# A hand-written order of the engines' work at both ends of a pipelined transformer layer

**Profile.** The page is one execution under the profiler, slowest core; times in us unless marked ns, Lnnn a source line. Parts: engine busy times, 40 slices in busy tenths (PEclk is TensorE's granted clock), DMA queues, the critical chain, the costliest instruction groups (busy, mean ns, idle before and its releaser), DMA issues.

```text
span 317.2 us, 7398 instructions
## 1 busy us (share of the span) xinstructions
PE 289.5 (91%) x2093; PEld 227.6 (72%) x2093; DVE 245.3 (77%) x945; ACT 161.6 (51%) x374; POOL 86.9 (27%) x191
## 2 busy tenths in 40 slices
PE   6893989999999999997999999997999999998690
PEld 4472767878878777876778777876778777886590
DVE  0478677888898888848899888858899888896553
ACT  2215274646556555645566555644566555655430
POOL 2002222133232323213232322223232322242211
PEclk9999899999999999999999999999999999999988
DMA  6211111020030303030030303030030301010101
GB/s 174 92 66 36 33 34 35 0 79 24 18 85 2 100 2 99 3 101 0 8 92 0 100 0 99 1 100 1 2 98 0 100 0 33 1 34 2 33 17 52
DMA packets 20669, 13.96 MB, mean 44 GB/s; under 512 B 1440, under 2 KB 18336, under 8 KB 20640
## 3 DMA queue, kind: packets, MB, share of 16 engines
q1 hardware_dynamic: 20208, 13.58, 14.6%
q10 hardware_dynamic: 432, 0.07, 0.1%
HBM read 9.45 MB, written 4.19 MB: 43 GB/s over the span
## 4 chain that ended last, share of the span: by engine, by line
PE 69%; DVE 11%; issue 8%; ACT 6%; POOL 3%; DMA 1%; POOLq 0%; DVEq 0%; SPq 0%; ACTq 0%
PE bank_y L726 20%; PE bank_h L718 16%; PE bank_o L767 11%; PE bank_s L746 9%; PE bank_a L733 4%; DVE g_sb L542 3%; ACT rootT L418 3%; PE bank_b L814 3%; PE bank_a L738 2%; DVE stats L570 2%; PE bank_b L738 2%; DMA xT<-XT 1%; PE bank_b L836 1%; ACT probsT L361 1%; DVE neg_max L558 1%
## 5 line engine op out<-in xcount | busy, mean ns | idle before, releaser
L726 PE MATMUL bank_y<-down_sb,r 128*128 128x128 f32 x768 | 105.0, 281 | 0.0
L726 PEld LDWEIGHTS bank_y<-down_sb,r 128*128 128x128 f32 x768 | 95.7, 193 | 12.1 <-issue 7.2
L718 PE MATMUL bank_h<-x1T,up_parts 128*128 128x512 f16 x288 | 78.2, 381 | 2.2 <-DVE g_sb L542 0.7
L373 ACT ACTIVATE r<-g_sb 128x512 f32<-128x512 f32 x96 | 60.2, 627 | 30.2 <-PE bank_y L726 23.3
L542 DVE SCALAR_TENSOR_TENSOR g_sb<-bank_h,rootT 128x512 f32<-128x512 f32 x64 | 42.1, 679 | 15.8 <-ACT rootT L418 15.3
L746 PE MATMUL bank_s<-xT,wT 128*128 128x512 f32 (+3 forms) x120 | 44.8, 458 | 3.6 <-ACT probsT L361 3.6
L767 PEld LDWEIGHTS bank_o<-vn,probsT 128*128 128x128 f32 x320 | 39.5, 198 | 8.2 <-issue 6.2
L767 PE MATMUL bank_o<-vn,probsT 128*128 128x128 f32 x320 | 40.0, 282 | 1.7 <-POOL vn L323 1.4
L361 ACT ACTIVATE probsT<-bank_s,shift 128x512 f32<-128x512 f32 (+3 forms) x60 | 31.9, 535 | 18.3 <-DVE shift L564 18.3
L718 PEld LDWEIGHTS bank_h<-x1T,up_parts 128*128 128x128 f16 x288 | 27.0, 99 | 18.9 <-DVE g_sb L542 5.8
L323 POOL TENSOR_TENSOR vn<-v_sb,prob_inv 128x512 f32<-128x512 f32 x15 | 16.3, 1088 | 84.5 <-DVE prob_inv L646 84.5
(11 more groups left out here) (112 smaller groups left out, 377.7 us busy)
## 6 DMA issues: line engine op xcount, KB each, us to landing
xT<-XT SPq DMA_DIRECT2D x16, 256.0 KB, 2.9
x_sb<-X SPq DMA_DIRECT2D x16, 256.0 KB, 3.2
out<-z_out SPq DMA_DIRECT2D x16, 256.0 KB, 2.3
up_sb<-up SPq DMA_DIRECT2D x1, 384.0 KB, 4.6
down_sb<-down SPq DMA_DIRECT2D x1, 384.0 KB, 5.4
wq_sb<-Wq SPq DMA_DIRECT2D x1, 64.0 KB, 2.2
wk_sb<-Wk SPq DMA_DIRECT2D x1, 64.0 KB, 2.3
bvr<-bv ACTq DMA_DIRECT2D x1, 64.0 KB, 3.3
```

Of the source, the lines that this page charges most:

```text
L373: act.activation(r2[b % 3][:], g_sb[b % 2][:], ACT.Square).then_inc(r2_set, 1)
L718: last = pe.matmul(bank_h[b % 2][:], up_parts[:, w, b], x1T[par][:, x], start=(n == 0), stop=(n == 2))
L726: last = pe.matmul(bank_y[:, t * E:(t + 1) * E], r2[b % 3][:, t * P:(t + 1) * P], down_sb[:, b], start=(b == 0 and t == 0), stop=(b == NB ...
```

**Starting point.**

| What | Value |
|---|---|
| time, median of 3 runs | 319.32 us (318.94 to 319.77) |
| profiled execution | 319.07 us, its span 317.2 us |
| TensorE (PE) busy | 289.5 us (91%) |
| VectorE (DVE), ScalarE (ACT), GpSimd (POOL) busy | 245.3, 161.6 and 86.9 us |
| PE busy in 24 to 32 us, in 32 to 40 us | 2.98 and 7.70 of 8 us |
| PE busy in 80 to 120 us, in 120 to 160 us | 39.71 and 38.00 of 40 us |
| PE busy in 280 to 290, 290 to 300 and 300 to 310 us | 8.46, 8.21 and 8.80 of 10 us |
| start of the projection in step 3, 4 and 15 | 48.40, 65.77 and 260.93 us |
| router's root of sequence 0 in SBUF (ACT rootT ends) | 43.89 us |
| attention of sequence 0 and 1 on PE | 18.33 us for 2.50 us, 31.30 us for 3.95 us |

**Computes.**

```python
q, k, v = x @ Wq.T + bq, x @ Wk.T + bk, x @ Wv.T + bv
s = where(j > i, -inf, q @ k.T / sqrt(128))
x = layernorm(x + softmax(s, axis=-2) @ v)          # softmax over the queries
# grouped router: sigmoid(x @ gate.T) + bias, the better of 2 groups of 4 experts, best 2 experts in it
w = 2.5 * scores_of_those_2 / (their sum + 1e-20)
routed = sum_e w_e * down_e @ relu(up_e @ x)**2       # 8 experts, 64 wide
shared = shared_down @ relu(shared_up @ x)**2         # 256 wide
x = layernorm(x + routed + shared)
```

**Change tried.** Each engine has its own list of operations for steps 0 to 3 and for steps 16 to 18; the operations themselves and their waits on data stay. In the loop the order stays but for the router's operation 6, which moves on VectorE from the head of a step to the end of the step before. In the opening, TensorE runs more filler matmuls (18, 4, 7 and 20 in place of 14 and 20, none of them before the second attention any more). In steps 16 to 18 the up blocks 4 and 5 of the last two sequences write the score banks, which no scores use by then. The first rows `xT[0]` are loaded from ScalarE's queue, and SyncE waits for them before it sends the gate and up weights. The diff is cut to its core; VectorE's, ScalarE's and GpSimd's lists are shown in part, TensorE's whole.

```diff
...
+        def score_bank(q, j):
+            return bank_h[j % 2] if j >= 2 and is_one_of(q, 0, 1) else bank_s[j % 2]
+        def up_bank(q, b):
+            return bank_s[b % 2] if b >= 4 and is_one_of(q, SEQ - 2, SEQ - 1) else bank_h[b % 2]
...
             sp.dma_start(wq_sb[:], Wq).then_inc(scores_in, 16)
             sp.dma_start(wk_sb[:], Wk).then_inc(scores_in, 16)
-            sp.dma_start(xT[0][:], XT[0]).then_inc(xT_in[0], 16)
             sp.dma_start(wvr[:, 0:E], WvT).then_inc(values_in, 16)
+            sp.wait_ge(xT_in[0], 16)
             sp.dma_start(gate_sb[:], gateT).then_inc(ups_in, 16)
             sp.dma_start(up_sb[:], up).then_inc(ups_in, 16)
...
         def _(act):
+            act.dma_start(xT[0][:], XT[0]).then_inc(xT_in[0], 16)
             act.dma_start(bk_sb[:], column(bk)).then_inc(biases_in, 16)
...
+            keep_projection(s[0])
+            exponentials(s[0], 0)
+            exponentials(s[0], 1)
+            exponentials(s[0], 2)
+            exponentials(s[0], 3)
+            keep_projection(s[1])
+            high_parts()
+            exponentials(s[1], 0)
+            keep_projection(s[2])
+            exponentials(s[1], 1)
+            exponentials(s[1], 2)
+            keep_x1T_high(s[0])
+            exponentials(s[1], 3)
+            gate_exponential(s[0])
+            shared_relu(s[0], 0)
...
+            square(s[SEQ - 3], 3)
+            gate_exponential(s[SEQ - 2])
+            square(s[SEQ - 3], 4)
+            shared_relu(s[SEQ - 2], 0)
+            square(s[SEQ - 3], 5)
+            shared_relu(s[SEQ - 2], 1)
+            square(s[SEQ - 2], 0)
+            square(s[SEQ - 2], 1)
+            guess_root(s[SEQ - 2])
+            spread_root(s[SEQ - 2])
+            keep_x1T_high(s[SEQ - 1])
+            keep_rootT(s[SEQ - 2])
+            gate_exponential(s[SEQ - 1])
+            square(s[SEQ - 2], 2)
+            square(s[SEQ - 2], 3)
+            square(s[SEQ - 2], 4)
+            square(s[SEQ - 2], 5)
...
+            reduce_largest()
+            key_max(s[0], 0)
+            key_max(s[0], 1)
+            keep_values(s[0], 0)
+            key_shift(s[0], 0)
+            key_shift(s[0], 1)
+            key_max(s[0], 2)
+            keep_values(s[0], 1)
+            key_shift(s[0], 2)
+            key_max(s[0], 3)
+            key_shift(s[0], 3)
+            invert_sums(s[0])
+            scale_first_values()
+            keep_values(s[1], 0)
+            split_gate()
+            attended(s[0])
+            y_sums(s[0])
+            key_max(s[1], 0)
...
+            key_max(s[2], 0)
+            route_link(s[0], 0)
+            route_link(s[0], 1)
+            route_link(s[0], 2)
+            route_link(s[0], 3)
+            route_link(s[0], 4)
+            route_link(s[0], 5)
+            route_link(s[0], 6)
+            keep_values(s[2], 0)
+            key_max(s[2], 1)
+            route_link(s[0], 8)
+            route_link(s[0], 9)
...
+            route_link(s[SEQ - 2], 8)
+            y_sums(s[SEQ - 1])
+            y_statistics(s[SEQ - 1])
+            route_link(s[SEQ - 2], 9)
+            route_link(s[SEQ - 2], 10)
+            route_link(s[SEQ - 2], 11)
+            route_link(s[SEQ - 2], 12)
+            route_end(s[SEQ - 2])
+            normalise_y(s[SEQ - 1])
+            add_experts(s[SEQ - 3])
+            z_sums(s[SEQ - 3])
+            z_statistics(s[SEQ - 3])
+            keep_x1T_low(s[SEQ - 1])
+            gated(s[SEQ - 2], 2)
+            gated(s[SEQ - 2], 3)
+            route_link(s[SEQ - 1], 0)
+            route_link(s[SEQ - 1], 1)
+            route_link(s[SEQ - 1], 2)
+            route_link(s[SEQ - 1], 3)
+            route_link(s[SEQ - 1], 4)
+            route_link(s[SEQ - 1], 5)
...
-                pe.matmul(bank_y[:, 0:P], warm16[:], warm16[:], start=True, stop=True)
+            def keep_warm(n):
+                for _ in range(n):
+                    pe.matmul(bank_o[:, 0:P], warm16[:], warm16[:], start=True, stop=True)
+            keep_warm(18)
             pe.wait_ge(scores_in, 16 * 2)
             pe.matmul(bank_a[:, 0:E], wk_sb[:], wq_sb[:], start=True, stop=True).then_inc(setup_made, 1)
...
             pe.matmul(bank_b[:, 1:2], wk_sb[:], bq_sb[:], start=True, stop=True)
             pe.matmul(bank_b[:, 2:3], bq_wide[:], bk_sb[:], start=True, stop=True).then_inc(setup_made, 1)
+            keep_warm(4)
             pe.wait_ge(setup_kept, 1)
...
+            def up_block(q, b):
+                if b == 0 and is_one_of(q, 0):
+                    pe.wait_ge(parts_set, PARTS)
+                    pe.wait_ge(experts_in, 16 * 2)
+                if b >= 4 and is_one_of(q, SEQ - 2):
+                    after(pe, exp_done, NT, q.k, 2 * NT)
+                elif b >= 4 and is_one_of(q, SEQ - 1):
+                    after_gated(pe, q, b - NB)
+                elif b < 2 and is_one_of(q, SEQ - 1):
+                    after_gated(pe, q, b - 4)
+                else:
+                    after_gated(pe, q, b - 2)
                 for n, (w, x) in enumerate(PRODUCTS):
-                    last = pe.matmul(bank_h[b % 2][:], up_parts[:, w, b], x1T[par][:, x], start=(n == 0), stop=(n == 2))
+                    last = pe.matmul(up_bank(q, b)[:], up_parts[:, w, b], x1T[q.par][:, x], start=(n == 0), stop=(n == 2))
                 last.then_inc(h_made, 1)
...
+            keep_warm(7)
+            project(s[0])
+            keep_warm(20)
+            turn_largest()
+            scores(s[0], 0)
+            scores(s[0], 1)
+            values(s[0], 0)
+            scores(s[0], 2)
+            scores(s[0], 3)
+            values(s[0], 1)
+            spread_largest()
+            project(s[1])
+            values(s[1], 0)
+            attend(s[0])
+            values(s[1], 1)
+            scores(s[1], 0)
+            scores(s[1], 1)
+            scores(s[1], 2)
+            scores(s[1], 3)
+            project(s[2])
+            values(s[2], 0)
+            turn_x1(s[0])
+            scores(s[2], 0)
+            gate_logits(s[0])
+            scores(s[2], 1)
+            up_block(s[0], 0)
+            attend(s[1])
+            values(s[2], 1)
+            project(s[3])
+            up_block(s[0], 1)
+            down_block(s[0], 0)
+            up_block(s[0], 2)
+            scores(s[2], 2)
+            scores(s[2], 3)
+            up_block(s[0], 3)
+            turn_root(s[0])
+            down_block(s[0], 1)
+            turn_x1(s[1])
+            values(s[3], 0)
+            scores(s[3], 0)
+            up_block(s[0], 4)
+            gate_logits(s[1])
+            attend(s[2])
+            values(s[3], 1)
+            up_block(s[0], 5)
+            scores(s[3], 1)
+            up_block(s[1], 0)
+            down_block(s[0], 2)
+            scores(s[3], 2)
+            down_block(s[0], 3)
+            down_block(s[0], 4)
+            up_block(s[1], 1)
+            down_block(s[0], 5)
+            scores(s[3], 3)
+            up_block(s[1], 2)
+            turn_x1(s[2])
+            up_block(s[1], 3)
+            turn_root(s[1])
+            down_block(s[1], 0)
+            down_block(s[1], 1)
+            up_block(s[1], 4)
+            down_block(s[1], 2)
+            gate_logits(s[2])
+            up_block(s[1], 5)
+            with pe.Fori(1, SEQ // 4) as turn:
+                for n in range(4):
+                    step(seq(turn, n), seq(turn, n - 1), seq(turn, n - 2), seq(turn, n - 3))
+            attend(s[SEQ - 1])
+            down_block(s[SEQ - 3], 3)
+            up_block(s[SEQ - 2], 0)
+            down_block(s[SEQ - 3], 4)
+            up_block(s[SEQ - 2], 1)
+            up_block(s[SEQ - 2], 2)
+            down_block(s[SEQ - 3], 5)
+            up_block(s[SEQ - 2], 3)
+            turn_x1(s[SEQ - 1])
+            down_block(s[SEQ - 2], 0)
+            turn_root(s[SEQ - 2])
+            up_block(s[SEQ - 2], 4)
+            gate_logits(s[SEQ - 1])
+            up_block(s[SEQ - 2], 5)
+            up_block(s[SEQ - 1], 0)
+            down_block(s[SEQ - 2], 1)
+            up_block(s[SEQ - 1], 1)
+            down_block(s[SEQ - 2], 2)
+            down_block(s[SEQ - 2], 3)
+            down_block(s[SEQ - 2], 4)
+            down_block(s[SEQ - 2], 5)
+            up_block(s[SEQ - 1], 2)
+            up_block(s[SEQ - 1], 3)
+            up_block(s[SEQ - 1], 4)
+            turn_root(s[SEQ - 1])
+            down_block(s[SEQ - 1], 0)
+            down_block(s[SEQ - 1], 1)
+            up_block(s[SEQ - 1], 5)
+            down_block(s[SEQ - 1], 2)
+            down_block(s[SEQ - 1], 3)
+            down_block(s[SEQ - 1], 4)
+            down_block(s[SEQ - 1], 5)
...
```

More of the change, by code:

```diff
@@ L12 @@
+from collections import namedtuple
 from contextlib import ExitStack
@@ L228, in _, with load, store @@
             sp.dma_start(x_sb[1][:], tokens(X, 1)).then_inc(x_in[1], 16)
[L230 to L245, removed]
-            for k in range(4):
[L248 to L253, removed]
+            def load(q):
+                after(sp, s_made, NT, q.k - 2, NT)
```

(256 more changed lines are left out.)

528 lines of the change are left out of this document (253 added, 275 removed).

**Outcome.** Faster: a run takes 4.6% less time than it did.

| | before | after |
|---|---|---|
| time | 319.13 us median (318.61 to 319.77) | 304.5 us median (304.11 to 304.65) |
| ratio after to before | | 0.9539 (95%: 0.9518 to 0.9559) |
| span of the profiled execution | 317.2 us | 302.7 us |
| start of the projection in step 4 | 65.77 us | 57.68 us |
| from there to the projection in step 15 | 195.16 us | 193.54 us |

What follows compares the result with a forecast made beforehand. The prediction took TensorE to set the loop's pace at 17.37 us per step, leaving gains only at the two ends: 319.3 - 7 (opening) - 4 (end) = 308.3 us, range 304 to 313 us.

Steps and rivals of the forecast that it cites:

- Opening, 7 us forecast: Up to step 4's start at 65.77 us: ready matmuls fill TensorE's waits, under half of about 16 us regained, 7 us.
- One microsecond of it: Within the opening's 7 us: 1 us was to come from earlier first rows.
- The rival of the slow clock: Opening, second attention 3.96 instead of 2.23 us: gain mostly clock, so fillers alone win 4 us or more; no chance given.
- Loop: "its twelve steps should take what they took": Loop from step 4: work and nearly its order unchanged, TensorE sets 17.37 us per step, so no time change.
- End, 4 us forecast: After step 15: up blocks ahead of the last router's chain in free banks take back 4 of 5.3 us.
- The feared way to the other side: Fixed lists at both ends: one operation waits for a late one, stalling everything behind, about 321 us; slower given 0.03.

**Why the prediction was right, and where its terms were off.**

The prediction said 308.3 us (304 to 313), as 7 us from the opening and 4 us from the end; the kernel takes 304.5 us. **The main cause is as forecast: TensorE sets the pace of the loop, and in the opening and at the end it stood idle behind chains over the other engines; the new lists put other sequences' ready matmuls into these holes.** With the old opening alone put back the kernel took 312.65 us, with the old end alone 309.24 us, and the traces have 8.09 us less up to step 4 and 4.73 us less from step 15 to the last down block, with 1.62 us more from the loop between. Most of the 3.8 us by which the forecast was too high lie in these three terms: 1.09 in the opening, 1.62 in the loop, 0.73 at the end.

- **Opening, 7 us forecast, 8.09 measured.** The mechanism held. The four steps need about 43.5 us of TensorE by the pieces of a loop step, and they had taken 59.2 us from the first projection; I gave the new order less than half of the excess, too little. TensorE is now busy 6.75 instead of 2.98 of the 8 us from 24 to 32, and the root of sequence 0 is in SBUF at 38.85 us (38.27 + 0.58) instead of 43.89; I had said about 37. Over all traces step 4 starts at 65.48 to 65.77 us with the old opening as it was and at 56.61 to 57.68 with the new one. Order, fillers and loads were put back together; how much of the gain is the order alone is not shown beyond what the load and the clock account for below.
- **One microsecond of it was to come from loading the first rows earlier. This step failed, its sign was wrong.** The first projection started at 7.85 instead of 6.55 us. The rows were no longer late, but two things stood ahead of the projection. The two score weights, which must come first, landed 3.0 and 3.2 us after their issue, 2.2 and 2.3 before; and eleven of the new fillers took 1.20 us between the work on these weights and the projection. With the rows put back on SyncE's queue the projection started at 7.08 us, against 7.69 to 7.85 in the four traces with the moved load, so the load cost 0.6 to 0.8 us instead of bringing 1. That step 4 then started 1.15 us earlier (56.53 against 57.68) has a second cause: the 20 fillers behind the projection took 1.71 instead of 2.10 us, and 1.19 to 2.10 in the four traces with the moved load; why they scatter is open, for the granted clock reads 1.00 at both ends of that range. The Trainium skill ("DMA: Bandwidth & Descriptors", Issuing engines are not separate DMA queues) says that transfers issued by different engines run on the same 16 DMA engines and interleave, and that issuing from several saves only the issue time. The landing times here agree.
- **The rival of the slow clock** was only hinted at, by the second attention's 3.96 us. Before, the granted clock was 0.94 and 0.85 of 2.4 GHz in the stretches from 24 to 32 and 32 to 40 us, that is, partly at the 1.2 GHz level, after TensorE had stood idle for 2.8 and 1.4 us. Fillers in that hole of the old kernel brought the attention to 2.50 us and step 4 forward by 1.38 us. The clock alone is therefore about a sixth of the opening's gain. (The 20 fillers of the old opening stood ahead of the first attention, at 16.70 us; ahead of the second there were none.)
- **Loop: "its twelve steps should take what they took". This step failed by 1.62 us.** I had seen the one operation that moved in the loop, and gave it no price because VectorE has slack in a step. It has none at a turn end, where the loop goes back to its head: there VectorE works nothing from the end of one turn to the first operation of the next, 3.81 us from start to start before (138.29 to 142.10) and 3.17 after (130.20 to 133.37). What follows (norm, score maxima, shifts, exponentials) comes late, and TensorE waited 1.64 us at the first turn end and 3.2 us at both. With the operation ahead of the gap it waits 0.86 and 1.6 us. Put back to the head of the step, it cost 1.35 us in the loop, and the kernel took 305.91 us; the 0.27 us left are within the loop's scatter from trace to trace. The Trainium skill ("Runtime: NRT & Kernel Launch", Instruction fetch mechanics) says that a taken branch to instructions that are not at hand makes the engine fetch them by DMA before it goes on. The trace fits in part: the gap begins at the turn's branch, and a packet of the instruction queue moves in it. But with the data transfers held out of it, that packet moved alone and took about 0.4 us (0.9% of the 16 engines' time in 3 us), and 3.01 of 3.17 us of the gap stayed. That the fetch is what fills the gap is argued, not shown. Why the gap is mostly longer when the moved operation heads the turn (3.46 to 3.81 us in three kernels, against 2.99 to 3.47 in five) is open too.
- **End, 4 us forecast, 4.73 measured.** The two waits for the root (1.37 and 2.69 us) are gone, and with them the slow matmuls behind the second: the last root's transpose and the down block after it took 1.11 and 1.91 us before, 0.66 and 1.06 in the run of the old kernel with fillers in its first hole, whose clock held and whose end took 48.02 us instead of 48.77: the clock is the small part here too. In the kernel before, six down blocks were still to come behind that transpose, not the four of the prediction, with two up blocks between them; now it is six and one. TensorE takes 26.85 us for steps 16 to 18 now, near the 26.1 us that I had reckoned as the least. The score banks are what makes the order possible: without them the kernel took 311.05 us and the end 49.01 us, since TensorE then waited 1.50, 2.35 and 0.61 us for gated blocks.
- **The feared way to the other side, one late operation that holds up a fixed list (321 us), did not come.** The first scores stand behind the weights' maximum, whose load is held back, but VectorE had it at 9.66 us (8.72 + 0.94), and TensorE went from its fillers to its transpose at 11.59 us without a wait. The fillers themselves are in the way: what the scores read from ScalarE had been ready at 10.45 us (9.76 + 0.69). Whether fewer fillers would do was not tried.

**What to carry to other kernels.**

Where one engine is full in the steady loop, its holes at the two ends are worth a list of their own: sum the engine's work there at the loop's rate, compare it with the stretch it takes, and move ready work of other sequences into the waits, with free banks where a buffer stands in the way. Price even a small operation by the place where it moves, above all at the head or tail of a hardware loop's turn. And when a load is moved to another queue, ask which earlier small transfers it will now run beside. Before a difference of 1 us between two traces is put down to an edit, look at what the same stretch takes in the other traces that have it unchanged.

**What the runs showed of the hardware.**

- VectorE paid at both turn ends of its loop in all eight kernels here: 2.99 to 3.81 us from the start of the last operation (0.69 us long) to the next one. With store and loads held away from that moment it was 3.01 and 2.99 us, against 3.05 to 3.47 in the four kernels with the same order.
- The same hole can end at either clock level. Before the last root's transpose TensorE waited 2.69 us before the change and 2.67 us in the run with fillers; the transpose behind it then took 1.11 us in the one and 0.66 us in the other.
